# Macaron block with routed experts: register loads a step ahead, gate products in quarters, an earlier table copy

## The diff under test

In the visits, TensorE and VectorE read each visit's expert once, a step before its first use, and keep it in a register. The gate product takes the gate matrix, widened with zeros to 32 columns, as the weight and the tokens as the moving side; the four tiles of a group go to four bands of 32 partitions, ScalarE copies the 128 x 128 result to SBUF, and a transpose brings it back to one token per partition. VectorE reads the logits from PSUM where it copied them first. The copy of the input rows to the table is issued before the small loads.

```diff
     SHIFT = P.bit_length() - 1
+    GQ = P // G4
     assert P << SHIFT == P * P and CZ == C + E and ROW == CZ + C
...
         w_all = sb("w_all", [P, 4 * C], F32)
-        wgate = sb("wgate", [P, E], F32)
+        wgate = sb("wgate", [P, GQ], F32)
         b_qkv = sb("b_qkv", [P, 3], F32)
...
         MOE_AT = 2 * (4 * 2 * T // 2) + 4 * QT * P
+        lgT, _ = carve(MOE_AT, 2 * P)
+        lgT = lgT.rearrange("p (r c) -> p r c", r=2)
         rows_in, at = carve(0, NT * ROW)
...
                 step(s)
+        def expert_of(eng, n):
+            return eng.value_load(etab[0:1, n:n + 1], min_val=max(0, n - NT + 1), max_val=min(n, E - 1))
         def landed(f, s):
...
         x_out, ones_out = sem("x_out"), sem("ones_out")
+        logit_mul, logit_got = sem("logit_mul"), sem("logit_got")
         slot_in = [sem(f"slot_in{r}") for r in range(RING)]
...
             sp.dma_start(w2_sb[:], w2.rearrange("e (k p) c -> p e k c", p=P)).then_inc(w2_in, DMA)
+            sp.dma_start(rows_d[:, CZ:ROW], x_rows).then_inc(x_out, DMA)
             sp.wait_ge(bias_split, 1)
...
             sp.dma_start(bp_all[:], b_proj.rearrange("(o c) -> o c", o=1).broadcast_to([P, C])).then_inc(small_in, DMA)
-            sp.dma_start(rows_d[:, CZ:ROW], x_rows).then_inc(x_out, DMA)
             def store_rows(f):
...
                 v.wait_ge(wprep_pe, 2)
-                v.tensor_copy(wgate[:], ps[:, 2, 0:E]).then_inc(wprep_got, 1)
+                put(v.memset(wgate[:], 0.0))
+                own()
+                v.tensor_copy(wgate[:, 0:E], ps[:, 2, 0:E]).then_inc(wprep_got, 1)
                 v.wait_ge(wprep_pe, 3)
...
             def route(f):
                 v.wait_ge(logits_done, f + 1)
-                put(v.tensor_copy(logit[:], ps[:, 7, 0:NT * E].rearrange("p (a e) -> p a e", e=E)))
-                own()
-                put(v.tensor_reduce(gmax[:, 0, :], logit[:], AX_X, ALU.max))
-                own()
-                v.tensor_tensor(gtmp[:], logit[:], over_e(gmax[:, 0, :]), ALU.subtract).then_inc(gate_sub, 1)
-                put(v.tensor_tensor(logit[:], logit[:], over_e(gmax[:, 0, :]), ALU.is_equal))
+                found = ps[:, 6:8, :].rearrange("p b (t q) -> p (b t) q", q=GQ)[:, :, 0:E]
+                put(v.tensor_reduce(gmax[:, 0, :], found, AX_X, ALU.max))
+                own()
+                v.tensor_tensor(gtmp[:], found, over_e(gmax[:, 0, :]), ALU.subtract).then_inc(gate_sub, 1)
+                put(v.tensor_tensor(logit[:], found, over_e(gmax[:, 0, :]), ALU.is_equal))
                 own()
...
                     v.wait_ge(wprep_got, 3)
+                expert = {0: expert_of(v, 0)}
                 def step(s):
                     if s < NV:
-                        e = v.value_load(etab[0:1, s:s + 1], min_val=max(0, s - NT + 1), max_val=min(s, E - 1))
                         if s >= 2:
                             v.wait_ge(gelu_done, base + s - 1)
-                        v.tensor_copy(w1_now[:, s % 2, :], w1_sb[:, bass.ds(e, 1), :].rearrange("p e f -> p (e f)")).then_inc(w1_got, 1)
+                        v.tensor_copy(w1_now[:, s % 2, :], w1_sb[:, bass.ds(expert[s], 1), :].rearrange("p e f -> p (e f)")).then_inc(w1_got, 1)
                     if s < NT:
                         v.tensor_copy(zT[:, s * P:(s + 1) * P], ps[:, s % 2, 0:P]).then_inc(xt_got, 1)
+                    if s + 1 < NV:
+                        expert[s + 1] = expert_of(v, s + 1)
                     u = s - 2
                     if u >= 0:
-                        at_e = v.value_load(etab[0:1, u:u + 1], min_val=max(0, u - NT + 1), max_val=min(u, E - 1))
+                        at_e = expert.pop(u)
                         v.wait_ge(down_done, base + u + 1)
...
         def _(act):
+            def take_logits(f, g):
+                act.wait_ge(logit_mul, NG * f + g + 1)
+                act.copy(lgT[:, g % 2, :], ps[:, 4 + g % 2, 0:P]).then_inc(logit_got, 1)
             def gate(f):
...
             for g in take_transposes(act, 0):
-                pass
+                if g > 0:
+                    take_logits(0, g - 1)
+            take_logits(0, NG - 1)
             gate(0)
             for g in take_transposes(act, 2):
-                pass
+                if g > 0:
+                    take_logits(1, g - 1)
+            take_logits(1, NG - 1)
             gate(1)
...
             def gate(f, n):
-                def logits(g):
+                def quarters(g):
                     pe.wait_ge(zt_got, NG * n + g + 1)
-                    for a in range(G4 * g, G4 * g + G4):
-                        mm = pe.matmul(ps[:, 7, a * E:(a + 1) * E], zT[:, a * P:(a + 1) * P], wgate[:], start=True, stop=True)
-                    return mm
+                    for q in range(G4):
+                        t = G4 * g + q
+                        mm = pe.matmul(ps[GQ * q:GQ * (q + 1), 4 + g % 2, 0:P], wgate[:], zT[:, t * P:(t + 1) * P], start=True, stop=True)
+                    mm.then_inc(logit_mul, 1)
+                def by_token(g):
+                    pe.wait_ge(logit_got, NG * f + g + 1)
+                    at = g % (NG // 2) * P
+                    return pe.transpose(ps[:, 6 + g // (NG // 2), at:at + P], lgT[:, g % 2, :], ident[:])
                 for g in transposes(pe, n):
+                    if g >= 1:
+                        quarters(g - 1)
                     if g >= 2:
-                        logits(g - 2)
-                logits(NG - 2)
-                logits(NG - 1).then_inc(logits_done, 1)
+                        by_token(g - 2)
+                quarters(NG - 1)
+                by_token(NG - 2)
+                by_token(NG - 1).then_inc(logits_done, 1)
                 pe.wait_ge(onehot_done, f + 1)
...
                     pe.wait_ge(bias_back, DMA)
+                expert = {}
                 def step(s):
...
                     if 0 <= n < NV:
-                        at_e = pe.value_load(etab[0:1, n:n + 1], min_val=max(0, n - NT + 1), max_val=min(n, E - 1))
                         pe.wait_ge(w1_got, base + n + 1)
                             mm = pe.matmul(ps[:, 2 + n % 2, k * P:(k + 1) * P], w1_now[:, n % 2, k * P:(k + 1) * P],
-                                           zT[:, bass.ds((n - at_e) * P, P)], start=True, stop=True)
+                                           zT[:, bass.ds((n - expert[n]) * P, P)], start=True, stop=True)
                         mm.then_inc(up_done, 1)
+                    if s < NV:
+                        expert[s] = expert_of(pe, s)
                     u = s - 2
                     if u >= 0:
-                        e = pe.value_load(etab[0:1, u:u + 1], min_val=max(0, u - NT + 1), max_val=min(u, E - 1))
+                        e = expert.pop(u)
                         pe.wait_ge(gelu_done, base + u + 1)
```

## The computation

```python
x = x + 0.5 * ffn(layernorm(x), wg_red, wg, w1, b1, w2, b2)
x = x + attention(layernorm(x), ...)          # 16 heads of 8, causal, with low-rank terms
x = x + 0.5 * ffn(layernorm(x), wg_red, wg, w1, b1, w2, b2)

def ffn(x, wg_red, wg, w1, b1, w2, b2):       # 8 experts, 128 -> 512 -> 128
    xr = x @ wg_red.T
    wg_unit = wg / jnp.maximum(jnp.linalg.norm(wg, axis=1, keepdims=True), EPS)
    gates = softmax(xr @ wg_unit.T, axis=1)
    indices_s = argmax(gates, axis=1); scores = max(gates, axis=1)
    for e in range(8):
        mask = (indices_s == e)[:, None]
        h = gelu(x @ w1[e] + b1[e], approximate=False)
        out = out + mask * (h @ w2[e] + b2[e])
    return out * scores[:, None]
```

## Where the time went without the edit

| | |
|---|---|
| time, median of 3 runs | 844.03 us (841.32 to 848.40) |
| the profiled execution: time, span | 846.74 us, 845.0 us |
| granted TensorE clock, mean | 0.927 |
| busy: PE, PE weight load | 687.3 us (81%), 406.7 us (48%) |
| busy: DVE, ACT, POOL | 581.9 (69%), 442.4 (52%), 310.8 us (37%) |
| chain of waits, by engine | PE 53%, DVE 22%, ACT 12%, issue 6%, DMA 3%, POOL 3% |
| chain, largest lines | L814 13%, L645 12%, L1355 11%, L1282 9%, L771 8% |
| chain, gate products L1316 | 3% |

### Profiler output for the unedited kernel

The page is one execution under the profiler, slowest core; times in us unless marked ns, Lnnn a source line. Parts: engine busy times, 40 slices in busy tenths (PEclk is TensorE's granted clock), DMA queues, the critical chain, the costliest instruction groups (busy, mean ns, idle before and its releaser), DMA issues.

```text
span 845.0 us, 21514 instructions
## 1 busy us (share of the span) xinstructions
PE 687.3 (81%) x7410; PEld 406.7 (48%) x7410; DVE 581.9 (69%) x1371; ACT 442.4 (52%) x798; POOL 310.8 (37%) x528
## 2 busy tenths in 40 slices
PE   2829888737665998999999999999998876398886
PEld 1718777624321333433334433344433376187775
DVE  6483333387676997999999999999994085834332
ACT  1204444315222776777777777777777722044443
POOL 5017753433222322333223433224433220277533
PEclk9999999967675999999999999999999995599998
DMA  9543310086731001111011111011100020433100
GB/s 299 124 122 105 97 39 26 30 203 219 242 125 47 25 27 46 48 49 36 16 46 49 47 48 27 25 47 49 48 5 4 2 76 25 125 104 97 36 29 26
DMA packets 61619, 59.96 MB, mean 71 GB/s; under 512 B 9241, under 2 KB 49033, under 8 KB 61516
## 3 DMA queue, kind: packets, MB, share of 16 engines
q1 hardware_dynamic: 56396, 45.74, 18.9%
q0 software_dynamic: 5120, 12.85, 5.2%
HBM read 34.74 MB, written 23.73 MB: 69 GB/s over the span
## 4 chain that ended last, share of the span: by engine, by line
PE 53%; DVE 22%; ACT 12%; issue 6%; DMA 3%; POOL 3%; POOLq 0%; SPq 0%; DVEq 0%; ACTq 0%
PE ps L814 13%; DVE mxb L645 12%; PE ps L1355 11%; ACT arena L1282 9%; PE ps L771 8%; PE ps L795 6%; PE ps L765 4%; PE ps L1316 3%; PE ps L738 2%; PE ps L824 2%; DVE stats L1093 2%; DVE z_sb L1113 1%; ACT arena L568 1%; PE ps L901 1%; PE ps L1330 1%
## 5 line engine op out<-in xcount | busy, mean ns | idle before, releaser
L645 DVE TENSOR_REDUCE mxb<-ps 128x4 f32<-128x512 f32 x576 | 357.7, 683 | 31.5 <-PE ps L771 27.4
L568 ACT ACTIVATE arena<-ps 128x1024 f32<-128x1024 f32 (+3 forms) x384 | 297.1, 814 | 97.1 <-PE ps L795 91.4
L814 PE MATMUL ps<-arena 128*32 128x256 f32 (+3 forms) x3072 | 183.2, 336 | 5.0 <-POOL arena L531 3.8
L1282 ACT ACTIVATE arena<-ps,arena 128x128 f32<-128x128 f32 x312 | 89.2, 369 | 153.9 <-PE ps L1355 153.9
L531 POOL TENSOR_SCALAR_AFFINE_SELECT arena<-arena 128x256 f32<-128x256 f32 x256 | 101.4, 406 | 125.6 <-ACT arena L568 122.8
L771 PE MATMUL ps<-arena 56*128 56x128 bf16 (+2 forms) x1280 | 116.9, 270 | 21.1 <-DVE mxb L645 18.4
L795 PE MATMUL ps<-arena 59*128 59x512 bf16 (+3 forms) x768 | 122.6, 331 | 7.5 <-ACT arena L568 3.8
L1355 PE MATMUL ps<-zT,arena 128*128 (+1 forms) x624 | 92.5, 293 | 24.7 <-ACT arena L1282 23.8
L814 PEld LDWEIGHTS ps<-arena 128*32 128x32 f32 x3072 | 66.5, 108 | 83.4 <-issue 60.7
L771 PEld LDWEIGHTS ps<-arena 56*128 56x128 bf16 x1280 | 50.2, 96 | 101.5 <-DVE mxb L645 78.3
L1355 PEld LDWEIGHTS ps<-zT,arena 128*128 128x128 f32 x624 | 78.5, 197 | 38.9 <-issue 38.4
(11 more groups left out here) (161 smaller groups left out, 610.8 us busy)
## 6 DMA issues: line engine op xcount, KB each, us to landing
arena<-k_d SPq DMA_DIRECT2D x32, 224.0 KB
arena<-q_d SPq DMA_DIRECT2D x224, 32.0 KB
k_d<-arena SPq DMA_DIRECT2D x16, 384.0 KB, 3.8
rows_d<-z_sb SPq DMA_DIRECT2D x8, 544.0 KB, 5.7
q_d<-arena SPq DMA_DIRECT2D x8, 384.0 KB, 3.0
x_sb<-in_L_attn_x_dram SPq DMA_DIRECT2D x4, 512.0 KB, 5.9
w_sb<-in_L_ffn_w_dram SPq DMA_DIRECT2D x1, 2048.0 KB, 8.4
rows_d<-in_L_attn_x_dram SPq DMA_DIRECT2D x1, 2048.0 KB, 11.6
```

The source lines that it names most:

```text
L568: act.activation(prob[:, t % PRING, g, :, 0:n], ps[:, 2 * g:2 * g + 2, 0:n], ACT.Exp, scale=SCALE).then_inc(exp_done[g], 1)
L645: v.tensor_reduce(outs, ins, AX_X, ALU.max).then_inc(ring_free, 1)
L814: mm = pe.matmul(ps[32 * h:32 * h + 32, PV_BANK, CW - n + lo:CW - n + hi], v_aug[:, r, j, h, :], prob[:, t % PRING, h // 2, h % 2, lo:hi], ...
L1282: gelu = act.activation(hT[:, n % 2, k, :], ps[:, 2 + n % 2, k * P:(k + 1) * P], ACT.Gelu, bias=w1_now[:, n % 2, F + k:F + k + 1])
```

## Expected

The prediction took TensorE to limit the visits and to lag its input in the gates. From 844 us it subtracted 19 for visits, 13 for gates and 1, giving 811, taken as 812 for losses at the seams; range 801 to 826.

## Measured

Change in run time: -6.8%.

The changed kernel takes 786.88 us (median of 6 runs, 783.85 to 792.48) against 844.1 us for the kernel before on the same chip: a ratio of 0.9317, 95% interval 0.9282 to 0.9352, 57 us less. The profiled execution took 792.48 us with a span of 790.7 us.

A forecast was written before the change was run, and what follows sets the result against it.

The forecast's parts named there:

- What sets the time of a visit: Settled visits: TensorE is the limit, 2.52 us from up-product to up-product, standing still 0.30 us just before the up-product.
- That the load ahead of the up-products costs and the one ahead of the down-products hides: TensorE's visits: the register load before the up-product causes the 0.30 us idle; before the down-product it hides behind running up-products.
- I count 0.20 to 0.28 us of the 0.30, over 78 visits: likeliest 19 us.: Both stages of visits: removing the exposed load regains most of the idle time, 16 to 22 us; some arithmetic stays.
- That VectorE has over half a microsecond of slack: Visits: VectorE, like ScalarE with 1.15 us of Gelu, has over half a microsecond to spare in a 2.22 us visit.
- The gates, 13 us in both and 0.8 for the dropped copy: Two gates: faster groups save 6.5 us per gate; dropping the copy of the logits saves 0.4 us, twice.
- a group of four tiles at 1.5 us: Gate: a group falls from 2.46 to about 1.5 us, with eight products at 0.32 us and one more transpose at 0.24.
- The earlier copy of the input rows removes nothing: Before the first gather: the table was waited for through the tokens, so no gain; small loads may be pushed back, with slack.

## Looking back

### Why the prediction was wrong

The forecast was 812 us (801 to 826); 786.9 were measured. The direction and the sum for the gates were right; the visits, put at 19 us, gave 43 to 44, for a reason that was itself wrong.

- *What sets the time of a visit.* The prediction took TensorE's array for the limit, with a stop of 0.30 us per visit. The cause of the measured gain is another: TensorE's instruction sequencer was the limit of both stages of visits. In one visit of 2.52 us it executed two register loads (0.30 us each, about 0.64 us from the start of the load to the next instruction, with the range check), the address steps and three steps on semaphores, one right behind the other, and the array waited for it. With one load less on TensorE a visit takes 1.96 us; over 78 visits that is 44 us, and the kernel with only the visits changed (VectorE's loads too) went from 843.9 to 800.9 us. The proof is the kernel that kept both loads at their old places but dropped the five address steps of the down-products: 791.1 us against 833.3 us with them.
- *That the load ahead of the up-products costs and the one ahead of the down-products hides.* This is the step of the reasoning that failed. With a single load put back ahead of the up-products the kernel took 797.9 us, only 11 more than the changed one; with two loads ahead of the down-products, where the prediction thought them hidden, it took 834.9 us. The total counts; the place mainly decides where the stop is seen.
- *"I count 0.20 to 0.28 us of the 0.30, over 78 visits: likeliest 19 us."* This is the term that was mis-sized: it measured 0.56 us per visit, 44 us over 78. The idle time of the matmul rows was taken for the loss. The up-product started 0.58 us after the transpose before the change and 0.11 us with it, a loss of 0.47 us where the profile showed 0.30 of idle time, and a further 0.09 us went in the products after each stop, which started 0.99 us apart instead of 0.90. The row of the weight loads in the same trace, which the prediction did not use, had 0.49 us of idle time. The Trainium skill, page "Perfetto Trace Analysis", section "Per-instruction lifecycle" with its part on tensor engine instructions, says that the end shown for a matmul is estimated; by that, a gap between the end of one record and the start of the next is not a measured time, and in this case the starts do give the right sum.
- *That VectorE has over half a microsecond of slack.* It had, against a visit of 2.2 us and with its loads moved: in the changed kernel it stands still for 1.07 us of a visit of 1.96 us ahead of its weighted sum, with its one register load in that time. With its loads put back the visits were 2.14 us apart and the kernel took 802.8 us: VectorE's half of the change is worth 16 us, but only since TensorE's half is there. With TensorE's loads back and VectorE's moved the kernel took 833.3 us against 846.5 before, which is what the gates give by themselves.
- *The gates, 13 us in both and 0.8 for the dropped copy.* The sum was right: 14 us lie between the kernel with the visits alone (800.9) and the whole change (786.9). The two traces give 7.8 us for the first gate and 4.2 for the second. The step behind the sum, a group of four tiles at 1.5 us, was right only in the mean of two values, and that is luck: it added 0.95 us of transposes, a time at the lower clock (the second gate of the kernel before has it at a granted clock of 0.50), to 0.32 us of products from a stretch at full clock. Groups took 1.85 us at 0.50, and 1.05 us at 1.00 (in the second gate too, in the kernel with one load ahead of the up-products, 673.58 to 674.63). The prediction did not ask at which clock the gate would run. The six traces with this gate differ in it, and their first gather starts 5.7 to 7.8 us earlier than in the kernel before.
- *The earlier copy of the input rows removes nothing.* Right: the tokens or the stores of the normalised rows came last in every trace, never the copy. In the trace of the changed kernel the first gather waited for those stores, which the earlier copy had pushed back, about 0.6 us longer than for the tokens; in the traces of the other kernels with this copy it did not.

### What to carry to other kernels

Where an engine picks its operands with run-time registers, lay out its sequencer's own records (loads, checks, address steps, semaphores) over one round of the loop, from start to start and not by their recorded durations: if they follow one another through the whole round, the stream is the limit, however busy the array looks. Then every such step taken out pays, nearly wherever it stands, until the array's own time is reached; a load with its check was the dearest of them, and five address steps together cost as much. Computing an address once and using it five times is the next thing to try; it was not tried here. Measure a stop in a stream of matmuls from start to start against a stretch without one, since the idle time shown can be too small (0.30 us for 0.56 here). After freeing one engine, look for the same fault in the next.

### What the runs showed of the hardware that had not been expected

- A register load on TensorE took 0.30 us, its range arithmetic 0.15 us and its assertion 0.02 us, but 0.64 us pass from the start of the load to the next instruction (92.05 to 92.69 us in the visit shown). Address steps recorded at 46 to 51 ns start 0.125 to 0.15 us apart (L1365: four of them from 92.8 to 93.2). The record is less than half of the time that an address step takes.
- In the kernel before, weight loads filled 78.4 of the 102.4 us of the first stage of visits (77%) and matmuls 86.2 us (84%). The same stretch of the changed kernel is 80.9 us, 21.5 us shorter with the same products: more than the 16.2 us that the matmul rows leave free, less than the 24.0 us that the weight-load rows leave free.
- The transfer of 2 MB issued in the queue behind the weights held SyncE for 10.99 us; issued later, into an empty queue, it held it for 0.63 us. It landed 22.1 us after its issue in the first case and 11.6 us in the second. What decides this was not tried.
- The unchanged attention took 534.4 us in one profiled execution and 536.4 in the other. Differences of this size between two traces say nothing about a change.
- The same gate took 1.85 us for a group of four tiles until the granted clock rose and 1.05 us from then on. In the first gate of the six traces with it, the first record of full clock is at 23.6 to 30.6 us, though TensorE had the same work in all of them, and the first gather starts between 50.7 and 52.9 us. A difference of 2 us between two such traces is no effect of an edit.
